# Regrouped matmuls and PSUM buffers in the feed-forward blocks, and one wider exponential in attention

## The edit

- Gate and up: one TensorE operation per half of 1024 tokens does 8 gate and 8 up matmuls; gate and up views of one half lie in one pair of banks, those of the next half in another. Before, one operation did the gate of both halves, and one the up of both.
- Down: one TensorE operation per half of the output columns does 24 matmuls and waits for VectorE's reading of its own bank alone. Before, one operation of 48 matmuls filled both banks, and waited until both had been read.
- Attention: the scores of two key tiles fill all 2048 columns of PS0, and one exponential of 2048 columns reads them. The score matmuls of the next two tiles wait for that exponential. Before, each tile had its own exponential of 1024 columns and waited for the one two tiles back.

```diff
 # gate and up
-  t_g = ph.op("tensor", g_fn, deps=[t_lg, grp_ev_h[1], t_silu[k-2], t_silu[k-1]])
...
+  par = k % 2
+  gview = PS0[:, 1024:1536] if par == 0 else PS1[:, 0:512]
+  uview = PS0[:, 1536:2048] if par == 0 else PS1[:, 512:1024]
...
+  t_mmgu = ph.op("tensor", gu_fn,
+                 deps=[t_lg, t_lu, grp_ev_h[th],
+                       t_silu.get((g, k - 2)),
+                       t_hmul.get((g, k - 2))],
+                 inc="mm")
 # down
-  t_dn = ph.op("tensor", dn_fn,
-      deps=[hmul_done, t_wd if (g == 0) else None,
-            t_stt.get((g, ti - 1, 0)), t_stt.get((g, ti - 1, 1)),
...
+  for oh in range(2):
+      dview = PS1[:, 1024 + oh * 512: 1536 + oh * 512]
...
+      t_down[(g, ti, oh)] = ph.op("tensor", dn_fn,
+          deps=[hmul_done, t_wd if (g == 0) else None,
+                t_stt.get((g, ti - 1, oh)),
+                t_stt.get((g - 1, 7, oh))],
+          inc="mm")
 # attention
-  for r in range(16):
-      pp = (r % 2) * 1024
...
-      t_mm = ph.op("tensor", st_fn, deps=[exp_last[r % 2]], inc="mm")
-      ... activation(expS[:, buf + r * 1024: buf + (r + 1) * 1024],
-                     PS0[:, pp:pp + 1024], AF.Exp, ...)
-      exp_last[r % 2] = t_exp[(qg, hp, r)]
+  for rr in range(8):
+      for kk in range(2):
+          r = rr * 2 + kk
+          pp = (r % 2) * 1024
...
+          t_mm = ph.op("tensor", st_fn, deps=[exp_last[0]], inc="mm")
+      ... activation(expS[:, buf + rr * 2048: buf + (rr + 1) * 2048],
+                     PS0[:, 0:2048], AF.Exp, ...)
+      exp_last[0] = t_exp[(qg, hp, rr)]
```

More of the change, by code:

```diff
@@ L425, in ffn_phase @@
                         hc = hc2 * 2 + hcl
[L427 to L462, removed]
@@ L463, in ffn_phase @@
-                        t_gu_mm[(g, hc2, hcl, 1)] = t_u
-                        gu_last[g] = t_u
                         for th in range(2):
                             k = hc * 2 + th
-                            t_silu[(g, k)] = ph.op(
[L468 to L472, removed]
+                            par = k % 2
@@ new lines, in ffn_phase, with gu_fn @@
+                            gview = PS0[:, 1024:1536] if par == 0 else PS1[:, 0:512]
+                            uview = PS0[:, 1536:2048] if par == 0 else PS1[:, 512:1024]
+                            def gu_fn(e, hcl=hcl, th=th, sl=sl, gview=gview, uview=uview):
+                                for dc in range(8):
+                                    lg = wslg[:, sl * 2048 + dc * 256 + hcl * 128:
+                                              sl * 2048 + dc * 256 + (hcl + 1) * 128]
+                                    rhs = xnfm[:, dc * 1024 + th * 512:
+                                               dc * 1024 + (th + 1) * 512]
+                                    e.matmul(gview, lg, rhs, start=(dc == 0), stop=(dc == 7))
+                                for dc in range(8):
+                                    lu = wslu[:, sl * 2048 + dc * 256 + hcl * 128:
+                                              sl * 2048 + dc * 256 + (hcl + 1) * 128]
+                                    rhs = xnfm[:, dc * 1024 + th * 512:
+                                               dc * 1024 + (th + 1) * 512]
+                                    inst = e.matmul(uview, lu, rhs, start=(dc == 0), stop=(dc == 7))
+                                return inst
@@ new lines, in ffn_phase @@
+                            t_mmgu = ph.op("tensor", gu_fn,
[3 more added lines that the diff above has]
+                                           inc="mm")
+                            t_gu_mm[(g, hc2, hcl, th)] = t_mmgu
+                            gu_last[g] = t_mmgu
+                            t_silu[(g, k)] = ph.op(
+                                "scalar", lambda e, gview=gview, th=th: e.activation(
+                                    sgb[:, (th % 2) * 512:(th % 2 + 1) * 512],
+                                    gview, AF.Silu),
+                                deps=[t_mmgu, t_hmul.get((g, k - 2)),
+                                      t_silu.get((g, k - 2))], inc="sc")
@@ L473, in ffn_phase @@
                             t_hmul[(g, k)] = ph.op(
-                                "vector", lambda e, hc=hc, th=th: e.tensor_mul(
+                                "vector", lambda e, uview=uview, hc=hc, th=th: e.tensor_mul(
                                     hsb[:, hc * 1024 + th * 512: hc * 1024 + (th + 1) * 512],
-                                    PS1[:, th * 512:(th + 1) * 512],
-                                    sgb[:, th * 512:(th + 1) * 512]),
-                                deps=[t_silu[(g, k)], t_u,
+                                    uview, sgb[:, (th % 2) * 512:(th % 2 + 1) * 512]),
@@ L479, in ffn_phase @@
+                                deps=[t_silu[(g, k)], t_mmgu,
                                       t_down.get((g - 1, 7, 1))], inc="ev")
@@ L490, in ffn_phase, with dn_fn @@
                     tt = g * 8 + ti
[L492 to L495, removed]
+                    for oh in range(2):
+                        dview = PS1[:, 1024 + oh * 512: 1536 + oh * 512]
+                        def dn_fn(e, ti=ti, oh=oh, dview=dview):
+                            for hc in range(24):
                                 inst = e.matmul(
-                                    PS1[:, 1024 + oh * 512: 1536 + oh * 512],
-                                    lh,
+                                    dview,
+                                    hsb[:, hc * 1024 + ti * 128: hc * 1024 + (ti + 1) * 128],
@@ L499, in dn_fn @@
                                     wdsb[:, hc * 1024 + oh * 512: hc * 1024 + (oh + 1) * 512],
                                     start=(hc == 0), stop=(hc == 23))
-                        return inst
-                    t_dn = ph.op(
-                        "tensor", dn_fn,
-                        deps=[hmul_done, t_wd if (g == 0) else None,
-                              t_stt.get((g, ti - 1, 0)), t_stt.get((g, ti - 1, 1)),
-                              t_stt.get((g - 1, 7, 0)), t_stt.get((g - 1, 7, 1))],
-                        inc="mm")
@@ L509, in ffn_phase @@
-                    t_down[(g, ti, 0)] = t_dn
-                    t_down[(g, ti, 1)] = t_dn
-                    for oh in range(2):
+                            return inst
+                        t_down[(g, ti, oh)] = ph.op(
+                            "tensor", dn_fn,
+                            deps=[hmul_done, t_wd if (g == 0) else None,
+                                  t_stt.get((g, ti - 1, oh)),
+                                  t_stt.get((g - 1, 7, oh))],
+                            inc="mm")
@@ L512, in ffn_phase @@
                         xom = 1 if with_prep else 2
                         t_stt[(g, ti, oh)] = ph.op(
-                            "vector", lambda e, ti=ti, oh=oh, xom=xom: e.scalar_tensor_tensor(
+                            "vector", lambda e, ti=ti, oh=oh, dview=dview, xom=xom: e.scalar_tensor_tensor(
                                 out=x1o[:, (ti % xom) * 1024 + oh * 512:
                                         (ti % xom) * 1024 + (oh + 1) * 512],
-                                in0=PS1[:, 1024 + oh * 512: 1536 + oh * 512], scalar=0.5,
+                                in0=dview, scalar=0.5,
@@ L520, in ffn_phase @@
                                 op0=ALU.mult, op1=ALU.add),
-                            deps=[t_dn,
+                            deps=[t_down[(g, ti, oh)],
                                   t_store[tt - xom] if tt >= xom else None],
@@ L843, in pv_fn @@
                     return inst
-                deps = [t_exp[(qg, hp, 15)]]
+                deps = [t_exp[(qg, hp, 7)]]
                 if half == 0 and par == 0:
@@ new lines, in attn_phase, with st_fn @@
+                    for rr in range(8):
+                        for kk in range(2):
+                            r = rr * 2 + kk
+                            pp = (r % 2) * 1024
+                            def st_fn(e, hp=hp, r=r, qg=qg, pp=pp):
+                                for par in range(2):
+                                    inst = e.matmul(
+                                        PS0[:, pp + par * 512: pp + (par + 1) * 512],
+                                        K_sb[64 * par:64 * par + 64,
+                                             hp * 2048 + r * 128:
+                                             hp * 2048 + (r + 1) * 128],
+                                        Q_sb[64 * par:64 * par + 64,
+                                             hp * 2048 + qg * 512:
+                                             hp * 2048 + (qg + 1) * 512],
+                                        start=True, stop=True)
+                                return inst
+                            t_mm = ph.op("tensor", st_fn,
+                                         deps=[exp_last[0]], inc="mm")
+                        t_exp[(qg, hp, rr)] = ph.op(
+                            "scalar", lambda e, hp=hp, rr=rr, buf=buf: e.activation(
```

(8 more changed lines are left out.)

## What the kernel has to compute

```python
x = x + 0.5 * ffn(layernorm(x))
x = x + attn(layernorm(x))        # gains and biases, 16 heads of 64
x = x + 0.5 * ffn(layernorm(x))

def ffn(x):                        # weights are int32 times 1/127
    h = silu(x @ wg.T) * (x @ wu.T)      # 3072 hidden
    return h @ wd.T
def attn(x):
    w = softmax(q @ k.T / 8)             # per head
    return w @ v
```

## The kernel as it stood

| what | us |
|---|---|
| median of 4 runs | 4608.49 |
| lowest and highest run | 4536.49, 4887.4 |
| profiled execution, its own time | 4532.89 |
| its span (slowest core) | 4531.4 |
| TensorE matmul busy (PE) | 3467.0 |
| ScalarE busy (ACT) | 1408.3 |
| VectorE busy (DVE) | 1023.9 |

### One profiled run, no edit

One profiled execution on the slowest core, in us unless ns is written; L12 is line 12 of the kernel. 1 busy time (PEld: TensorE's weight loads), 2 busy tenths in 40 slices (PEclk: granted clock), 3 DMA queues, 4 the chain that ended last, 5 costly groups with the idle time before them and its releaser, 6 DMA issues. The chain is left out here.

```text
span 4531.4 us, 56643 instructions; the slowest of 8 cores (4504.8 to 4531.4 us)
## 1 busy us (share of the span) xinstructions
PE 3467.0 (77%) x22790; PEld 1651.9 (36%) x22790; DVE 1023.9 (23%) x1686; ACT 1408.3 (31%) x1704; POOL 141.7 (3%) x267
## 2 busy tenths in 40 slices
PE   3379699487777774997987969948777777499798
PEld 2234344132244442443433434413224444244343
DVE  3421211233301112112113121123330111211211
ACT  0021010100299995111102111010029999511110
POOL 3200000100000000000000000010000000000000
PEclk9999899788899987998998989978889998799899
DMA  7933221500001112232203322150000111223220
GB/s 240 273 90 112 84 66 47 112 28 10 19 1 38 39 38 75 75 112 74 75 38 94 119 85 65 47 114 26 10 19 2 38 38 39 75 75 118 69 74 37
DMA packets 264656, 316.16 MB, mean 70 GB/s; under 512 B 8904, under 2 KB 205512, under 8 KB 263376
## 3 DMA queue, kind: packets, MB, share of 16 engines
q1 hardware_dynamic: 238160, 230.74, 17.7%
q0 software_dynamic: 26240, 81.80, 5.8%
HBM read 255.89 MB, written 69.21 MB: 72 GB/s over the span
## 5 line engine op out<-in xcount | busy, mean ns | idle before, releaser
L919 ACT ACTIVATE att_eS<-PS,cb 128x1024 bf16<-128x1024 f32 x1024 | 1037.3, 1185 | 23.1 <-PE PS L905 22.7
L905 PE MATMUL PS<-Q,K 64*128 64x512 bf16 x2048 | 436.5, 418 | 290.2 <-ACT att_eS L919 279.6
L836 PE MATMUL PS<-V,att_eS 128*128 128x65 bf16 x8192 | 375.1, 204 | 17.7 <-DVE att_x2b L868 17.2
L496 PE MATMUL PS<-a1s_wdsb,a1s_hsb 128*128 128x512 bf16 x1536 | 340.0, 382 | 51.9 <-DVE a1s_xo L514 45.2
L496 PE MATMUL PS<-cs_wdsb,cs_hsb 128*128 128x512 bf16 x1536 | 336.6, 379 | 51.2 <-DVE cs_xo L514 44.8
L836 PEld LDWEIGHTS PS<-V,att_eS 128*128 128x128 bf16 x8192 | 312.2, 104 | 151.2 <-issue 151.2
L432 PE MATMUL PS<-cs_xnfm,cs_wslg 128*128 128x512 bf16 x1536 | 355.2, 385 | 3.8 <-DVE cs_xnfm L399 3.8
L432 PE MATMUL PS<-a1s_xnfm,a1s_wslg 128*128 128x512 bf16 x1536 | 354.1, 384 | 3.8 <-DVE a1s_xnfm L399 3.8
L445 PE MATMUL PS<-a1s_xnfm,a1s_wslu 128*128 128x512 bf16 x1536 | 347.2, 379 | 0.0
L445 PE MATMUL PS<-cs_xnfm,cs_wslu 128*128 128x512 bf16 x1536 | 347.2, 379 | 0.0
L905 PEld LDWEIGHTS PS<-Q,K 64*128 64x128 bf16 x2048 | 125.7, 94 | 490.9 <-issue 436.9
(11 more groups left out here) (109 smaller groups left out, 2100.4 us busy)
## 6 DMA issues: line engine op xcount, KB each, us to landing
a1s_wslg<-wgT SPq DMA_DIRECT2D x48, 512.0 KB, 4.1
a1s_wslu<-wuT SPq DMA_DIRECT2D x48, 512.0 KB, 5.5
cs_wslg<-wgT SPq DMA_DIRECT2D x48, 512.0 KB, 4.1
cs_wslu<-wuT SPq DMA_DIRECT2D x48, 512.0 KB, 5.4
a1s_xst<-L_attn_x SPq DMA_DIRECT2D x32, 512.0 KB, 5.9
x1s<-a1s_xo POOLq DMA_DIRECT2D x32, 512.0 KB, 4.5
a2s_xst<-x1s SPq DMA_DIRECT2D x32, 512.0 KB, 3.4
att_x1q<-x1s SPq DMA_DIRECT2D x8, 2048.0 KB
```

The source lines that it names most:

```text
L496: inst = e.matmul(PS1[:, 1024 + oh * 512: 1536 + oh * 512], lh, wdsb[:, hc * 1024 + oh * 512: hc * 1024 + (oh + 1) * 512], start=(hc == 0) ...
L836: inst = e.matmul(PS1[:, (par * 2 + q2) * 512: (par * 2 + q2) * 512 + 65], expS[:, buf + kt * 1024 + par * 512 + qt * 128: buf + kt * 1024 ...
L905: inst = e.matmul(PS0[:, pp + par * 512: pp + (par + 1) * 512], K_sb[64 * par:64 * par + 64, hp * 2048 + r * 128: hp * 2048 + (r + 1) * 12 ...
L919: "scalar", lambda e, hp=hp, r=r, buf=buf, pp=pp: e.activation(expS[:, buf + r * 1024: buf + (r + 1) * 1024], PS0[:, pp:pp + 1024], AF.Exp ...
```

## Expected

ScalarE was taken to bound attention, 196.56 of 200 us busy. Attention +430 us and down matmuls -90 us summed to +340 us; the forecast was 4930 us, range 4800 to 5080, with slower at 0.93.

## Measured

The edit cost 11.3% of the run time.

| | before | after |
|---|---|---|
| median of all runs, us | 4608.49 (10 runs) | 5100.3 (7 runs) |
| lowest, us | 4529.02 | 5025.68 |
| ratio after/before, 95% interval | | 1.1132 [1.1034, 1.1231] |

The kernel became 11% slower. In some executions of either kernel a die has a lower TensorE clock and takes some per cent longer: the medians contain such runs, the ratios leave them out (the others of after took 5025.68 to 5031.73 us), and the profiled execution of after, 5163.22 us, has it on cores 0 to 3, so its rows are read from core 5. That core took 5006.9 us after and 4523.6 us before, +483 us.

A forecast was written before the change was run, and what follows sets the result against it.

The forecast's parts named there:

- The ring: Attention: exponential and next scores wait for each other in a chain; a two-tile round goes from 2.02 to 2.86 us, +430 us.
- the exponential of 2048 columns: Attention round: one exponential reading all of PS0 was put at 2.17 us of the 2.86 us chain.
- the two hand-overs: Attention round: two semaphores between scores and exponential, guessed at some 0.08 us.
- The clock: Attention: TensorE's granted clock of 0.92 may fall; scores at half clock add up to 0.3 us a round, 150 us more.
- half of that chance into the range: Attention: half the chance of the 150 us for scores at half clock went into the range 4800 to 5080 us.
- The down matmuls: Feed-forward down: idle of 45.2 and 44.8 us waiting for VectorE to empty both banks vanishes, -90 us.
- Gate and up: Feed-forward: gate and up wait 3.8 us already and gain at most that per phase kind.
- The strongest counter-case: Attention: wider exponential pays a fixed cost once, round about 2.2 us, down gain cancels the rest, 4610 us; within 2% 0.04.

## Afterwards

### Why the prediction was wrong in its size, and right in its direction

**The main cause.** The attention phases grew from 569.0 to 873.4 us each on one core. The change put the scores of two key tiles and one exponential of 2048 columns on the whole of PS0, where two halves had been used in turn. The scores then wait for the exponential and the exponential for the scores, in a ring; one turn of it, two key tiles, is a round. ScalarE, the limit of attention, had waited 23.1 us in all for its inputs; after the change it waits 654.9 us. With the old attention loop put back, and the rest of the change kept, the kernel took 4402.17 us, 0.9729 of the kernel before, where the whole change takes 1.1132 of it. The loss has two parts, the ring at full clock and the lower clock of TensorE in it, and the prediction put only the first into its sum.

**The ring: right, in part by luck.** The prediction said that a round of two tiles would go from 2.02 to 2.86 us, +430 us over 512 rounds, at the clock that attention had. The changed kernel with TensorE's clock brought back by added matmul work (told under the clock) shows 2.81 us a round: 0.79 us times 512, about 405 us. Two errors in it cancelled: the exponential of 2048 columns takes 1.97 us, not 2.17, and the two hand-overs 0.14 and 0.09 us, not 0.08 together. The Trainium skill (ScalarE: Activation LUTs, What ACT_TABLE_LOAD costs) gives about 1990 ns for an exponential of 2048 columns with a bias operand; the 1967 ns of the trace agree.

**The clock: the step that failed.** The prediction saw that TensorE's share would fall and its clock might follow, priced half clock at 0.3 us a round or 150 us, and put "half of that chance into the range". In the trace the rounds of attention run at 0.50, 1.2 GHz, and four score matmuls take 1.04 us instead of 0.61. That is 0.43 us on the ring, 220 us over 512 rounds. The term was too small by a third, and it belonged wholly into the sum. What shows that the clock is the cause: when each matmul with V was made four times as wide, which adds TensorE work under the exponential and changes no dependency, the clock stood at 1.00, the scores at 0.61 us, and the kernel took 1.0696 of the time before instead of 1.1132. In that one kernel the scores took 1.04 us until the first wide matmuls with V had run, and 0.60 us behind them, when the clock had risen. The two attention phases became 182 us shorter by added work, although the wider matmuls waited 48.2 us for VectorE, and not 5.2 us.

Why it stayed low can be read in the windows. Both kernels enter the rounds of attention at 0.50. Before, the matmuls with V filled TensorE to 9.29 of 10 us at that clock, and it rose to 0.89 and 1.00 in the next two windows. After, TensorE stands still for 1.21 us of each 3.25 us round, is busy 6.14 to 6.36 of 10 us, and the clock does not rise before the rounds end. The Trainium skill (TensorE: Matmul & The Clock Gate, What's actually happening) puts it that "the default state is throttled, and activity releases the throttle"; the trace agrees. How much work would just have been enough was not tried.

**The down matmuls: right, and somewhat too small.** The prediction was -90 us, from the waits of 45.2 and 44.8 us for VectorE to empty both banks. These waits are gone (what is left is 7.5 us in the two first and 7.5 us in the two second feed-forward phases, for the product of silu and up), but the four feed-forward phases became 117 us shorter on one core, and with the old attention loop the kernel is 122 us faster than before. A wait costs more than its idle time, since the last matmul before it also runs to its full 0.38 us while in a stream one follows another every 0.22 us: over 56 waits some 9 us, an estimate from these two durations. Gate and up also begin without their waits of 3.8 us, some 8 us in all. The remainder, some 10 us, was not separated, and the gate and up part and the down part were not undone one by one.

**A silent loss of overlap, not a fixed cost.** The strongest counter-case was that most of an exponential's 1.0 us is a fixed cost that the wide one saves. With the wide exponential split into two and the waits left alone the kernel took 5098.5 us, 1.1271 of the time before: in the ring the width does save 0.15 us a round, about 77 us. Against the two overlapping exponentials of before it saves 0.05 us a round, 1.97 instead of 2.02, and for that ScalarE waits 1.28 us in each.

**The sum.** Ring +405, clock +220, feed-forward -120: +505 us. Between the lowest runs of 4529.02 and 5025.68 us lie 497 us, between the medians of 4608.49 and 5100.3 us 492 us, and on the core read here 483 us. The two attention phases there grew by 609 us, some 16 us less than ring and clock together; what makes up the 16 us was not looked for. The prediction's terms add up to +340 us, which from 4608.49 us would be 4948 us; it forecast 4930 us and does not say where the 18 us went. The 165 us between the two sums are the clock, +220, less 25 us of the ring and 30 us of the feed-forward part. The median of 5100.3 us lies above the upper bound of 5080 us, the lowest run of 5025.68 us below it.

### What to carry to other kernels

Before merging two instructions of the engine that sets the pace, ask what runs while it works: if the wider one takes both halves of a double buffer, its whole feed comes onto the path, once per round, and the 0.05 us that the wider one saved here doesn't pay for that. When a change lengthens TensorE's wait in every round (here from 0.61 us in 2.02 us to 1.21 us in 3.25 us), price its matmuls on the path at half clock too, as a case with a weight of its own and not as a tail, and look in the rows whether the stage begins at half clock and what had lifted it. Splitting an accumulation so that each bank is handed over by itself can be worth somewhat more than the waits it removes: here 90 us of waits, with the regrouped gate and up, became about 120 us.

### What was unexpected on the hardware

- Added work made the kernel faster: 8192 matmuls of 260 instead of 65 columns, with nothing else changed, brought the kernel from 1.1132 to 1.0696 of the time before, with a clock of 1.00 instead of 0.50 in the rounds of attention.
- The low clock held through 830 us of rounds (1180 to 2010 us), although TensorE showed itself busy 125 of 200 us there; before it was 0.92 at 143.63 of 200 us. A pause of 1.21 us in every 3.25 us went with a clock that did not rise.
- Exponentials of 1024 columns start 1.0 us apart in a stream, but two of them alone take 2.12 us, and one of 2048 columns 1.97 us.
